# A Mamba block at the head of a four-block kernel: taps spread by TensorE, softplus in wide operations, three buffers for the products with C

### Which function is being tuned?

```python
def L0_attn(x, ...):
    proj = einsum('bld,od->blo', x, W_in)
    x_s, z, B_s, C_s, dt = split(proj, [256, 512, 528, 544], axis=-1)
    xc = conv1d(x_s, conv_w)[..., :l] + conv_b       # depthwise, 4 taps
    x_s = silu(xc)
    dt = softplus(einsum('blr,dr->bld', dt, W_dt) + b_dt)
    A = -exp(A_log)
    # per step: h = exp(dt_t*A)*h + dt_t*b_t*u_t ; y = einsum('bdn,bn->bd', h, c_t)
    y = selective_scan(x_s, dt, A, B_s, C_s) + x_s * D
    return layernorm(x + einsum('bld,od->blo', y * silu(z), W_out)) * ln_g + ln_b

x = x + layernorm(L0_attn(layernorm(x)))
x = x + layernorm(L0_ffn(layernorm(x)))     # soft tree, 256 leaves
x = x + layernorm(L1_attn(layernorm(x)))    # 4 retention layers
x = x + layernorm(L1_ffn(layernorm(x)))     # 8 experts, one per token
```

### Which lines change?

The taps are loaded as one row (4 KB) by ScalarE's queue, and TensorE spreads them over the 128 partitions with two products with a row of ones, into banks 5 and 7, from which VectorE reads them. The small weights are loaded ahead of the projection weights under a semaphore of their own. The fills at the start go from 9 to 4, those at the scan from 14 to 9. The bias product of each half of the convolution moves behind the products for dt, B and C. ScalarE copies the turned rows ahead of the work on A. The last steps of softplus, three pairs of operations and a fourth, become operations over both halves. The products with C get three buffers, and the last two of them are added in the other order. GpSimd centres X ahead of making the diagonal of D.

```diff
--- before.py
+++ after.py
@@ -37,6 +37,7 @@
 ROW_GROUPS = (0, 2, 8, 16)
 POOL_STATES = (5, 8, 11, 14)
 POOL_LEAD = 3
+SUM_ORDER = tuple(range(NSTATE - 2)) + (NSTATE - 1, NSTATE - 2)
 DVE_STATES = tuple(n for n in range(NSTATE) if n not in POOL_STATES)
 RANK = 8
 
@@ -170,9 +171,9 @@
 
 FOLD_BANK = (4, 6, 7, 6)
 FILL = {
-    "start": 9, "a_norm": 1, "skip": 4, "y_out": 1, "turn_b": 10, "routes": 0, "turn_l": 7, "load_r": 6,
+    "start": 4, "a_norm": 1, "skip": 4, "y_out": 1, "turn_b": 10, "routes": 0, "turn_l": 7, "load_r": 6,
     "keys": 0, "queries": 0, "out": 1, "up": 0, "down": 0, "turn1": 1, "turn_y": 2, "turn2": 1, "turn_x": 2, "gelus":
-    0, "scan": 14}
+    0, "scan": 9}
 
 FILL_AT = {
     ("routes", -1, 0): 1, ("turn_b", -1, 1): 1, ("load_r", -1, 0): 6, ("leaf_sum", -1, 1): 2, ("keys", 0, 0): 1,
@@ -231,7 +232,7 @@
             rows = halves(name, copies)
             return [rows[:, r * HALVES:(r + 1) * HALVES, :] for r in range(copies)]
 
-        Dbu, DbuP, Hs, Hc = ring("Dbu", 2), ring("DbuP", 2), ring("Hs", 3), ring("Hc", 2)
+        Dbu, DbuP, Hs, Hc = ring("Dbu", 2), ring("DbuP", 2), ring("Hs", 3), ring("Hc", 3)
         Bsb = sbuf("Bsb", len(POOL_STATES) * S).rearrange("p (n s) -> p n s", s=S)
 
         def product_of(n):
@@ -273,8 +274,8 @@
         Brow = [bank[b].rearrange("p (r s) -> p r s", r=2) for b in (3, 6)]
 
 
-        x_in, ident_in, head_in, const_in, wt_in, cb_in, wx_in, wz_in, tap_in, wout_in, wb_in, wd_in, stored = sems(
-            "x_in", "ident_in", "head_in", "const_in", "wt_in", "cb_in", "wx_in", "wz_in", "tap_in", "wout_in", "wb_in", "wd_in", "stored")
+        x_in, ident_in, head_in, const_in, wt_in, cb_in, ws_in, wx_in, wz_in, tap_in, wout_in, wb_in, wd_in, stored = sems(
+            "x_in", "ident_in", "head_in", "const_in", "wt_in", "cb_in", "ws_in", "wx_in", "wz_in", "tap_in", "wout_in", "wb_in", "wd_in", "stored")
         wl_in = [sem(f"wl_in{l}") for l in range(LAYERS)]
         dve_steps, pool_steps, act_steps, set_up, idle_set, va_zero = sems(
             "dve_steps", "pool_steps", "act_steps", "set_up", "idle_set", "va_zero")
@@ -285,7 +286,7 @@
         rows_in = [sem(f"rows_in{i}") for i in range(len(ROW_GROUPS) - 1)]
         b_rows_in = [sem(f"b_rows_in{i}") for i in range(2)]
         dt_done, abs_exp_ln, dt_ready = sems("dt_done", "abs_exp_ln", "dt_ready")
-        dt_parts = [sem(f"dt_parts{h}") for h in range(HALVES)]
+        dt_parts, taps_spread = sems("dt_parts", "taps_spread")
         conv_done, z_done, uz_tanh, uz_ready = sems("conv_done", "z_done", "uz_tanh", "uz_ready")
         da_zero, b_spread, dbu_ready, dbu_pool, da_ready, scanned, hc_ready, hc_last, hc_used = sems(
             "da_zero", "b_spread", "dbu_ready", "dbu_pool", "da_ready", "scanned", "hc_ready", "hc_last", "hc_used")
@@ -339,9 +340,9 @@
         def _(sync):
             sync.dma_start(X[:, :, 0:D], x.rearrange("(t p) d -> p t d", p=P)).then_inc(x_in, 16)
             sync.dma_start(Cs[:, CS["ident"]], const[:, CS["ident"]]).then_inc(ident_in, 16)
-            first = slice(WA["x"].start, WA["dskip"].stop)
-            sync.dma_start(Wa[:, first], wa[:, first]).then_inc(wx_in, 16)
-            sync.dma_start(Wa[:, WA["tap"]], wa[:, WA["tap"]]).then_inc(tap_in, 16)
+            small = slice(WA["bc"].start, WA["dskip"].stop)
+            sync.dma_start(Wa[:, small], wa[:, small]).then_inc(ws_in, 16)
+            sync.dma_start(Wa[:, WA["x"]], wa[:, WA["x"]]).then_inc(wx_in, 16)
             sync.dma_start(Wa[:, WA["z"]], wa[:, WA["z"]]).then_inc(wz_in, 16)
             head, tail = slice(CS["quarter"].start, CS["centre"].stop), slice(CS["centre"].stop, CS_W)
             sync.dma_start(Cs[:, head], const[:, head]).then_inc(head_in, 16)
@@ -399,23 +400,22 @@
             for t in range(TILES):
                 rstd_of_variance(in_var, in_rstd, t + 1, t)
 
+            pool.wait_ge(a_normed, TILES)
+            for t in range(TILES):
+                pool.tensor_tensor(X[:, t, 0:D], X[:, t, 0:D], mv[:, t, 0:1].broadcast_to((P, D)), ALU.subtract).then_inc(d_diag, 1)
             pool.wait_ge(head_in, 16)
-            pool.wait_ge(wx_in, 16)
+            pool.wait_ge(ws_in, 16)
             for h in range(HALVES):
                 pool.tensor_tensor(DiagD[:, tile(h)], quarter, Wa[:, WA["dskip"]][:, h:h + 1].broadcast_to((P, P)),
                                    ALU.mult).then_inc(d_diag, 1)
-
-            pool.wait_ge(a_normed, TILES)
-            for t in range(TILES):
-                pool.tensor_tensor(X[:, t, 0:D], X[:, t, 0:D], mv[:, t, 0:1].broadcast_to((P, D)), ALU.subtract).then_inc(d_diag, 1)
 
             for n in range(NSTATE - 1):
                 if n in ROW_GROUPS:
                     pool.wait_ge(rows_in[ROW_GROUPS.index(n)], 16)
                 pool.wait_ge(scanned, n + 1)
-                if n >= 2:
-                    pool.wait_ge(hc_used, n - 1)
-                pool.tensor_tensor(Hc[n % 2], Hs[n % 3], Crow[:, n:n + 1, :].broadcast_to((P, HALVES, S)),
+                if n >= 3:
+                    pool.wait_ge(hc_used, n - 2)
+                pool.tensor_tensor(Hc[n % 3], Hs[n % 3], Crow[:, n:n + 1, :].broadcast_to((P, HALVES, S)),
                                    ALU.mult).then_inc(hc_ready, 1)
                 if n + POOL_LEAD + 1 in POOL_STATES:
                     state = n + POOL_LEAD + 1
@@ -472,18 +472,19 @@
                 act.wait_ge(ready, count)
                 act.activation(sq[:, t, :], rows, ACT.Square, scale=ROOT, accum_out=ss[:, t:t + 1]).then_inc(done, 1)
 
+            act.dma_start(Wa[0:1, WA["tap"]], wa[0:1, WA["tap"]]).then_inc(tap_in, 16)
             act.dma_start(Wt[0:RANK, :], wt).then_inc(wt_in, 16)
             act.dma_start(Cb[0:1, :], cb).then_inc(cb_in, 16)
             act.preload_act_table_set("natural_log_exp_and_others")
             act.wait_ge(dt_w, 1)
             act.copy(Wdt, bank[2][:, 0:INNER]).then_inc(dt_wc, 1)
-            act.wait_ge(wx_in, 16)
+            for t in range(TILES):
+                act.wait_ge(a_turned, t + 1)
+                act.copy(Xt[:, TAPS - 1 + t * P:TAPS - 1 + (t + 1) * P], bank[t][:, 0:P]).then_inc(a_rows, 1)
+            act.wait_ge(ws_in, 16)
             own.put(act.activation(Aneg, Wa[:, WA["alog"]], ACT.Exp))
             own.settle()
             own.put(act.mul(Aneg, Aneg, -1.0))
-            for t in range(TILES):
-                act.wait_ge(a_turned, t + 1)
-                act.copy(Xt[:, TAPS - 1 + t * P:TAPS - 1 + (t + 1) * P], bank[t][:, 0:P]).then_inc(a_rows, 1)
             for h in range(HALVES):
                 act.wait_ge(dt_done, h + 1)
                 act.activation(Ab[:, h, :], bank[2 + 4 * h][:, 0:S], ACT.Abs, bias=Wa[:, WA["b_dt"]][:, h:h + 1]).then_inc(abs_exp_ln, 1)
@@ -657,39 +658,34 @@
                                   ALU.mult).then_inc(a_normed, 1)
             own.put(dve.tensor_copy(mean0, mv))
             own.settle()
+            dve.wait_ge(wx_in, 16)
+            taps = "p (k c) -> p k c"
+            for side in range(2):
+                dve.wait_ge(taps_spread, side + 1)
+                pair = slice(2 * side * INNER, 2 * (side + 1) * INNER)
+                dve.tensor_tensor(Wk[:, pair].rearrange(taps, k=2), Wa[:, WA["x"]].unsqueeze(1).broadcast_to((P, 2, INNER)),
+                                  bank[(5, 7)[side]].rearrange(taps, k=2), ALU.mult).then_inc(conv_w, 1)
             dve.wait_ge(a_rows, TILES)
             for r in range(2):
                 dve.memset(Da[r][:, :, 0:1], 0.0).then_inc(da_zero, 1)
-            dve.wait_ge(wx_in, 16)
-            dve.wait_ge(tap_in, 16)
-            taps = "p (k c) -> p k c"
-            for side in range(2):
-                pair = slice(2 * side * INNER, 2 * (side + 1) * INNER)
-                dve.tensor_tensor(Wk[:, pair].rearrange(taps, k=2), Wa[:, WA["x"]].unsqueeze(1).broadcast_to((P, 2, INNER)),
-                                  Wa[:, WA["tap"]][:, pair].rearrange(taps, k=2), ALU.mult).then_inc(conv_w, 1)
+            dve.wait_ge(ws_in, 16)
 
             def positive_part(h):
                 dve.wait_ge(abs_exp_ln, h + 1)
                 dve.tensor_scalar(Dt[:, h, :], bank[2 + 4 * h][:, 0:S], Wa[:, WA["b_dt"]][:, h:h + 1], 0.0, ALU.add,
-                                  ALU.max).then_inc(dt_parts[h], 1)
-
-            def add_lost_digits(h):
-
-                dve.wait_ge(abs_exp_ln, HALVES + h + 1)
-                dve.tensor_scalar(Hi[:, h, :], Ex[:, h, :], 1.0, -1.0, ALU.add, ALU.add).then_inc(dt_parts[h], 1)
-                dve.wait_ge(dt_parts[h], 2)
-                dve.tensor_tensor(Hi[:, h, :], Ex[:, h, :], Hi[:, h, :], ALU.subtract).then_inc(dt_parts[h], 1)
-                dve.wait_ge(dt_parts[h], 3)
-                dve.tensor_tensor(Dt[:, h, :], Dt[:, h, :], Hi[:, h, :], ALU.add).then_inc(dt_parts[h], 1)
+                                  ALU.max).then_inc(dt_parts, 1)
 
             for h in range(HALVES):
                 positive_part(h)
```

(47 more changed lines are left out.)

### Where does the old version spend its time?

One profiled execution on the slowest core, in us unless ns is written; L12 is line 12 of the kernel. 1 busy time (PEld: TensorE's weight loads), 2 busy tenths in 40 slices (PEclk: granted clock), 3 DMA queues, 4 the chain that ended last, 5 costly groups with the idle time before them and its releaser, 6 DMA issues.

```text
span 161.4 us, 2810 instructions; the slowest of 8 cores (156.0 to 161.4 us)
## 1 busy us (share of the span) xinstructions
PE 145.6 (90%) x1005; PEld 93.2 (58%) x1018; DVE 91.9 (57%) x246; ACT 72.8 (45%) x240; POOL 69.3 (43%) x104
## 2 busy tenths in 40 slices
PE   7999999999999989989989998899989998979970
PEld 2356654444526655457655666567656666469960
DVE  1246799799975563455535474346536464325583
ACT  3128544556670546453533452352533453366830
POOL 2340045899991531242553251523452253642412
PEclk9999999999999999999999999999999999999997
DMA  3950464999910000000000000000000000000001
GB/s 68 204 180 8 71 193 120 313 326 327 407 70 0 0 0 4 0 0 0 4 0 0 4 0 2 0 2 4 4 0 0 0 0 4 0 0 0 4 0 33
DMA packets 3535, 9.49 MB, mean 59 GB/s; under 512 B 401, under 2 KB 1985, under 8 KB 3266
## 3 DMA queue, kind: packets, MB, share of 16 engines
q1 hardware_dynamic: 3504, 9.30, 19.1%
q10 hardware_dynamic: 18, 0.02, 0.0%
HBM read 9.15 MB, written 0.16 MB: 58 GB/s over the span
## 4 chain that ended last, share of the span: by engine, by line
PE 61%; POOL 14%; DVE 8%; issue 6%; ACT 5%; DMA 4%; SPq 1%; POOLq 0%; DVEq 0%
PE psum L908 55%; POOL Hc L418 5%; POOL hr L457 4%; DMA Wa<-wa 4%; PE psum L1021 4%; DVE Ht L752 2%; POOL rs L386 2%; ACT sq L473 2%; ACT Ft L613 2%; PE psum L1110 1%; POOL ex L463 1%; POOL DbuP L427 1%; DVE Hn L748 1%; ACT L615 1%; DVE hv L837 1%
## 5 line engine op out<-in xcount | busy, mean ns | idle before, releaser
L908 PE MATMUL psum<-idle 128*128 128x512 bf16 x109 | 32.9, 396 | 1.5 <-DVE idle L651 1.0
L386 POOL TENSOR_TENSOR rs<-ss,mhalf 128x1 f32<-128x1 f32 x28 | 15.3, 548 | 33.5 <-ACT sq L473 33.5
L418 POOL TENSOR_TENSOR Hc<-Hs,Crow 128x512 f32<-128x512 f32 x15 | 18.8, 1269 | 13.2 <-DVE Hs L720 10.7
L457 POOL TENSOR_TENSOR hr<-hv,mhalf 128x8 f32<-128x8 f32 x8 | 13.2, 1647 | 16.9 <-DVE hv L837 16.9
L908 PE MATMUL psum<-Ht,Wl 128*128 128x128 f32 x112 | 18.5, 293 | 1.7 <-DVE Ht L752 1.4
L908 PEld LDWEIGHTS psum<-idle 128*128 128x128 bf16 x122 | 12.5, 106 | 11.5 <-issue 4.1
L908 PE MATMUL psum<-Hc,Cs 128*128 128x512 f32 x32 | 17.0, 627 | 0.7 <-POOL Hc L418 0.5
L512 ACT ACTIVATE psum<-Dt,Aneg 128x255 f32<-128x255 f32 x32 | 13.9, 469 | 7.9 <-DVE Hs L720 7.9
L908 PEld LDWEIGHTS psum<-Ht,Wl 128*128 128x128 f32 x112 | 14.3, 190 | 5.4 <-DVE Ht L752 4.2
L720 DVE TENSOR_TENSOR_SCAN Hs<-psum,Dbu 128x512 f32<-128x512 f32 x12 | 14.2, 1212 | 0.0
L473 ACT ACTIVATE sq<-psum 128x129 f32<-128x129 f32 x22 | 6.1, 279 | 16.2 <-PE psum L908 16.0
(11 more groups left out here) (197 smaller groups left out, 273.3 us busy)
## 6 DMA issues: line engine op xcount, KB each, us to landing
Wl<-wl SPq DMA_DIRECT2D x4, 705.0 KB, 18.7
Wd<-wd SPq DMA_DIRECT2D x1, 1092.0 KB
Crow<-bc_rows SPq DMA_DIRECT2D x1, 1024.0 KB, 14.4
Crow<-bc_rows SPq DMA_DIRECT2D x1, 768.0 KB, 10.0
Cs<-const SPq DMA_DIRECT2D x1, 679.0 KB, 15.3
Wa<-wa SPq DMA_DIRECT2D x1, 512.0 KB, 6.9
Bsb<-bc_rows SPq DMA_DIRECT2D x4, 128.0 KB, 10.2
Wb<-wb SPq DMA_DIRECT2D x1, 384.5 KB, 6.9
```

The source lines that it names most:

```text
L386: pool.tensor_tensor(rs[:, t:t + 1], ss[:, t:t + 1], mhalf[:, 0:1], ALU.pow).then_inc(done, 1)
L418: pool.tensor_tensor(Hc[n % 2], Hs[n % 3], Crow[:, n:n + 1, :].broadcast_to((P, HALVES, S)), ALU.mult).then_inc(hc_ready, 1)
L457: pool.tensor_tensor(hr[:, t, :], hv[:, t, :], mhalf, ALU.pow).then_inc(head_rstd, 1)
L908: return pe.matmul(dst, weights, rows, start=start, stop=stop, skip_group_check=shared)
```

### How long did it take before?

| what | value |
|---|---|
| median of 3 runs | 162.32 us (161.99 to 162.4) |
| the profiled execution's own time | 163.25 us |
| span of the profiled core (core 0, slowest) | 161.4 us |
| spans of the 8 cores | 161.4, 159.9, 156.0, 159.9, 159.7, 159.3, 159.9, 159.9 us |
| TensorE busy | 145.6 us (90%) |
| VectorE, ScalarE, GpSimd busy | 91.9, 72.8, 69.3 us |
| chain that ended last, by engine | PE 61%, POOL 14%, DVE 8%, issue 6%, ACT 5%, DMA 4% |
| chain, largest lines | PE at line 908 55%, GpSimd products with C at line 418 5% |

### What was expected?

TensorE was taken to set the pace before and within the scan. From 162.3 us, the scan's -1.6 and the front's +0.7 gave 161.4 us, with a range of 158.5 to 163.6.

### Faster or slower?

Run time went up by 1.5%.

The kernel with the change took 164.93 us (median of 4 runs, 164.82 to 165.0) against 162.33 us before (161.99 to 162.4, 4 runs): ratio 1.0151, 95% interval 1.0117 to 1.0186. It is slower by 2.6 us. I had predicted 161.4 us, in a range of 158.5 to 163.6. One execution of a run further down took 176.13 us with two cores at a granted clock of 0.83, and its figures go by the other three.

What follows compares the result with a forecast made beforehand.

Steps and rivals of the forecast that it cites:

- the scan: Products with C: five fewer fills start the sums 1.15 us earlier, about 0.4 us of TensorE idle taken up; -1.6 us.
- the front: Up to the convolution's end: tap spreads replace fills and biases, which come back behind; core 0 ends 0.3 to 1.4 later, +0.7.
- if TensorE speeds up where it does now: Condition on the +0.7 us before the scan: TensorE leaves half rate at the same place as in the kernel before.
- the base of the sum: Whole kernel: starts from 162.3 us and applies -1.6 and +0.7, with stretches taken from core 0's profile.
- The strongest way to the other side: Convolution: one-row spreads and fewer fills keep half rate, 8.3 us not 5.30; about 4 lost, near 164.5; slower overall 0.24.
- fewer fills at the start: Ahead of the convolution: with one-row spreads, named as leaving TensorE at half rate, time near 164.5 us.
- The forecast's other case: Convolution wholly at half rate from one-row spreads and fewer fills: near 164.5 us; slower overall 0.24.
- loads and softplus: Before the scan: slow cores wait for TensorE, not the taps; softplus in wide operations stays hidden behind the convolution.

Runs made afterwards that it cites:

- a run further down: Kernel before with only the two one-row bias products moved, behind the B and C product and between the convolution's halves: 163.65, 163.83 and 165.72 us against 161.87.

### Why was the prediction wrong?

**The main cause.** The change moves the two bias products of the convolution, which have a single row, from ahead of the dense products of the front to behind and between them, and TensorE then stays at half rate (1.2 GHz, not 2.4) through the whole convolution on the slowest cores. Its 16 records took 2 x 3.78 us there instead of 5.30, and it ended at 21.78 us instead of 18.10. The proof is a kernel that differs from the changed one only in running the two biases over 128 rows, 127 of them zero, and in the zeroing that this needs: 161.27 us with a ratio to the kernel before of 0.9963, where the change had 1.0151, and the convolution over at 18.20 us on the slowest core. Moving the two biases alone, in the kernel before, took 163.65 to 165.72 us against 161.87. The second one-row spread of the taps isn't what made the change slower than the kernel before, where one-row biases of the same 2.07 us stood in that place. It holds the rate back all the same: over 128 rows as well, the time was 159.57 us, a ratio of 0.9868.

**Right in direction, too small: the scan.** The forecast was 1.6 us less, from five fills fewer (1.15) and from idle time of TensorE that a third buffer and the exchange of the last two sums take up (0.4). The traces show 1.94 us (33.52 to 31.58 us from the end of the convolution to the first output product), and the scan's part alone measured a ratio of 0.9881, 159.9 against 161.87 us. There the fills brought 1.09 us and the rest 0.84.

**Wrong: the front.** The forecast was 0.7 us more, as the middle of 0.3 to 1.4, "if TensorE speeds up where it does now". That condition was the step that failed. I counted the late biases by their own length, 0.56 to 1.04 us each, and as neutral to the rate of their neighbours. They cost their length and also the rate: the front lost about 4.5 us (2.6 measured and 1.9 given back by the scan). By the traces of the two slowest cores the convolution ends 3.68 us later: the dense products begin 0.82 us earlier (9.06 for 9.88), the two biases add 2.30, and the convolution itself takes 2.19 more, for want of the full rate. The forecast's 0.3 to 1.4 is less than two biases of 0.56 to 1.04 us by 0.7 to 0.8 us, about the earlier start, which it did not name.

The trace of the kernel before had a hint. On core 1:

```profile
7.48 2.07 PE L908 MATMUL psum<-ones,Cb 1*128 1x256 f32 x4
9.48 2.08 PE L908 MATMUL psum<-Xt,Wdt 128*128 128x256 f32 x4
...
12.48 4.18 PE L908 MATMUL psum<-Xt,Wk 128*128 128x256 f32 x16
```

Five cores (1, 3, 4, 6 and 7) had one-row biases at half rate from 7.48 to 9.48 us, then dense products without a break, and the full rate from about 13 us: the convolution took 3.98 to 4.23 us there, 3.72 where it was all at full rate. After the change the dense stretch from 9.06 us is broken by a bias at 12.06, and the next one, of 3.7 us, at 16.92.

**Wrong: the base of the sum.** It took 162.3 us, the median, and moved it by what happens to core 0 of the profiled execution. That execution took 163.25 us, and its core 0 ended the convolution at 18.10 us with a span of 161.4, when the five cores of the hint ended it at 16.4 to 16.6 with spans of 159.7 to 159.9; in eight later executions of the kernel before the slowest core had 159.9 to 160.3. Against those five the convolution of the changed kernel ends some 5.2 us later, against core 0 3.7; the 4.5 of the front lies between.

**The strongest way to the other side happened.** It was written with 164.5 us: half rate through the whole convolution, 8.3 us, with the biases a loss of about 4. The measured time is 164.93, and the two halves took 7.56 us. I gave all outcomes on the slower side 0.24. It named one-row spreads and fewer fills as the cause and not the moved biases, and it priced a record at 0.52 us where 0.47 was measured, so that its nearness to the time is in part luck. The metric is the slowest of eight cores, so it was enough that three of them did this, while two were fast from about 13 us and ended at 158.7 and 159.4.

**Not the cause: fewer fills at the start.** The forecast's other case named them with the spreads. With 4 fills for 9 in the kernel before the ratio was 1.0017 (0.9991 to 1.0042), and in the changed kernel with the biases over 128 rows the 4 fills stayed, at 161.27 us.

**Right, and of no weight: loads and softplus.** The taps and the projection weights arrived in time (the first weights of the convolution were made at 6.01 us, the last by 9.86), and softplus stayed hidden; ScalarE waited 4.48 us for the second half of the convolution. Neither was run apart, and on the slowest core of the changed kernel TensorE waited for neither.

**When the full rate comes.** Every core starts at half rate (1.89 us for four fills that take 1.04 at full rate). TensorE of the slowest core was busy in 8.80 of 8.80 us from 13.2 to 22.0 us, and its records show half rate up to about 22 us. The Trainium skill, TensorE: Matmul & The Clock Gate, section What's actually happening, says that "the default state is throttled, and activity releases the throttle", and that the gate goes by how busy the engine has been. The trace agrees with the start at half rate. That being busy is enough it does not bear out, with those 8.80 us, and the measurement decides. On cores of one execution the full rate came at about 13, 16 to 17 and 22 us, though their products up to 12.06 us start within 0.02 us of each other. The same section of the Trainium skill has the gate's window free-running, so that the point of change varies by ±500 ns. The trace agrees that it varies, but with 9 us between the first core and the last.

**Open.** Why a given core falls into one group or the other can't be read from the traces, nor why products with one row hold the rate back. How many rows are enough wasn't tried, nor was the change of the front with the biases left where they had been. The second spread was tried over 128 rows only together with the biases.

### What carries over to other kernels?

Price a small product not only by its length but by what it does to the rate of its neighbours: while TensorE isn't at full rate yet, keep one-row products (biases, spreads of a row) out of the dense stretch, or pad them to 128 rows with zeros, which cost no time here: the ratio to the kernel before fell from 1.0151 to 0.9963 with the biases padded, and to 0.9868 with the second spread too. Where the metric is the slowest core, look at all cores of an execution before and after, for one core's trace may show the lucky case. And check that the core a forecast starts from is the usual slowest one: core 0 of the profiled execution before had a span of 161.4 us, where the others had at most 159.9. When an edit has two parts, time the part that looks sound alone: here it won 1.9 us that the other part hid.

### What did the runs show of the hardware that I had not expected?

- TensorE was busy without a pause from 13.2 to 22.0 us and stayed at half rate all that time, with 16 records of 128 rows in it and a group of one row between them; with the two groups of one row at 128 rows the slowest core was fast before 15.95 us.
- One-row products can also end the full rate. In the kernel with the scan's part alone, core 0 ran them from 5.92 to 6.98 us, busy in all of 5.00 to 7.00 us at a granted clock of 1.00; from 7.20 to 9.90 us it was busy in 2.70 of 2.70 us at a granted clock of 0.50. Five of seven cores at full rate fell so, and two did not. A single bias of 0.69 us between dense products brought none down, on core 0 after the change (14.84 us) or elsewhere.
- A one-row product is as long as one of 128 rows (1.22 us for both at half rate), but the next dense product started 1.15 us behind it and not 1.01, and at full rate 0.62 us and not 0.43. The weight load of that dense product began ahead of it behind 128 rows (14.62 us for a product at 14.83) and only with it behind one row (15.46 for 15.46).
- The column of the granted clock reads 1.00 at half rate too, as long as the core hasn't been at full rate yet (13.2 to 22.0 us on core 6 after the change); behind a fall it reads 0.50. Ahead of the first rise only the length of a record of known size tells the rate.
- On cores of one execution the full rate came at three different points, about 13, 16 to 17 and 22 us, and this made a spread of 4.4 us between spans (158.7 to 163.1).
